# Seven logit differences and Strassen's products in the feed-forward stage of a fused attention and gating layer

## The diff under test

- The logits: only differences to component 0 are computed. GpSimd subtracts the f32 weights of component 0 from those of components 1 to 7 (`make_difference`), and the difference is the stationary operand. The running maximum begins at max(0, difference 1), on ScalarE. There are 56 pieces of 16 matmuls for each half of the tokens where there were 64.
- The component outputs: two components (p = 0 to 3, a "round") and the two halves of the tokens and of the features form 2x2 blocks. They are computed by Strassen's scheme in Winograd's form with 7 products of 8 matmuls where there were 8. VectorE makes four sums of the weight blocks for each round (`combine`) and, once, four of the token blocks (`token_sums`). Several products add into a PSUM tile that ScalarE has first copied to SBUF (`snap_...`); VectorE adds the copies to PSUM (`add_...`).
- The attention weights: they are written to DRAM and read back by a DMA that repeats each row over 64 partitions. 12 of the 32 units of weighing the values move to the q, k, v stage.
- The scores: each matmul has 32 output columns and writes one of four groups of 32 partitions; there are still 4 for each product tile.
- The output: the projection gives features on the partitions, as do the gate and the output in DRAM, so the gate's transposes are gone, and the bias is a per-partition scalar, so the 32 bias matmuls are gone. The host transposes x and the output. Four store buffers take the place of two.

Lines that are removed are mostly left out below.

```diff
--- before.py
+++ after.py
...
+    def difference(d):
+        return ring[:, 4 + d % 4]
+    def load_stage(e, d):
+        if d >= 2:
+            e.wait_ge(diff_ok, d - 1)
+        e.dma_start(out=stage[:, d % 2, :], in_=ws_h[(d // 7) * 8 + d % 7 + 1]).then_inc(st_in[d % 2], 16)
...
+    def spread(e, j):
+        if j >= 2:
+            e.wait_ge(p2_ok, j - 1)
+        s, r = j // 16, 2 * (j % 16)
+        e.dma_start(out=abuf[:, j % 2, :],
+                    in_=scr_h[s, r:r + 2, :].unsqueeze(1).broadcast_to((2, 64, 2048))).then_inc(ab_in[j % 2], 16)
...
@@ -244,125 +340,188 @@
...
         def score_matmuls(j):
-            c, n = j // 4, j % 4
             e.wait_ge(prod_ok, j + 1)
+            if j == 0:
+                e.wait_ge(tr_out, NT)
+            i = j % 16
             pj = prod[:, j % 2, :].rearrange("p (m b) -> p m b", m=NSEQ)
-            for bh in range(2):
-                i = bh * 32 + n * 8 + c
-                for mp in range(2):
-                    mm = e.matmul(aux_bank(mp), Zr[:, 126 - 2 * i:254 - 2 * i],
-                                  pj[:, 2 * mp:2 * mp + 2, bh * 256:bh * 256 + 256],
-                                  start=(j == 0 and bh == 0), stop=(j == 31 and bh == 1))
+            for g in range(4):
+                mm = e.matmul(aux_bank(j // 16)[32 * g:32 * g + 32, :], Zr[:, 30 - 2 * i:62 - 2 * i],
+                              pj[:, :, g * 128:(g + 1) * 128], start=(i == 0), stop=(i == 15))
             mm.then_inc(sc_pe, 1)
...
+        def select(oc, n, h, ps):
+            e.wait_ge(diff_ok, oc * 7 + n)
+            d = oc * 7 + n - 1
+            for q in range(2):
+                tok = h * 1024 + q * 512
+                for k in range(KC):
+                    mm = e.matmul(ps[:, q * 512:(q + 1) * 512], difference(d)[:, k, :], xnT[:, k, tok:tok + 512],
+                                  start=(k == 0), stop=(k == KC - 1))
+            mm.then_inc(sel_pe, 1)
+        def select_read(oc, n, h):
+            if n == 1:
+                e.wait_ge(base_ok, oc * 2 + h + 1)
+            elif n < 7:
+                e.wait_ge(max_ok, max_step(oc, n, h))
+            else:
+                e.wait_ge(mask_ok, sel_step(oc, n, h))
+        def product(ps, stat, mov, first, done):
+            for q in range(2):
+                for k in range(KH):
+                    mm = e.matmul(ps[:, q * 512:(q + 1) * 512], stat[:, k, :], mov[:, k, q * 512:(q + 1) * 512],
+                                  start=(first and k == 0), stop=(k == KH - 1), skip_group_check=not first)
+            mm.then_inc(done, 1)
...
+        X21 = xnT[:, KH:KC, 0:1024]
+        X22 = xnT[:, KH:KC, 1024:2048]
+        def first_products(r):
...
+            a, b = 24 + 2 * r, 25 + 2 * r
...
                 e.wait_ge(qkv_out, NQKV)
...
+            else:
+                e.wait_ge(c21_ok, r)
+            product(sA, weight(a)[:, 0:KH, :], X11, True, p1_pe)
+            if r:
+                if p == 1:
+                    select_read(oc, 1, 1)
+                elif p == 0:
+                    select_read(oc - 1, 6, 1)
                 else:
...
+        def product_6(r):
+            e.wait_ge(comb_ok, 4 * r + 4)
+            e.wait_ge(s1_ok, r + 1)
+            product(sA, comb[:, r % 2, 1], Tx[:, 1], False, p6_pe)
+        def product_5(r):
+            oc, p = r // 4, r % 4
+            if p == 0 and oc:
+                select_read(oc - 1, 7, 1)
+            elif p == 1:
+                e.wait_ge(c12_ok, r)
+            elif p:
+                select_read(oc, 2 * p - 1, 1)
+            product(sC, comb[:, r % 2, 0], Tx[:, 0], True, p5_pe)
+        def product_3(r):
+            e.wait_ge(s5_ok, r + 1)
+            product(sC, comb[:, r % 2, 3], X22, False, p3_pe)
+        def product_7(r):
+            e.wait_ge(u2_ok, r + 1)
+            product(sA, comb[:, r % 2, 2], Tx[:, 2], False, p7_pe)
+        def product_4(r):
+            e.wait_ge(u3_ok, r + 1)
+            weight_wait(e, 25 + 2 * r)
+            product(sA, weight(25 + 2 * r)[:, KH:KC, :], Tx[:, 3], False, p4_pe)
+        def short_round(oc):
+            r = 4 * oc
+            first_products(r)
+            if oc:
+                select_read(oc - 1, 7, 0)
+            else:
+                e.wait_ge(dif_ok, 2)
+            select(oc, 1, 0, sD)
+            product_6(r)
+            product_5(r)
+            product_7(r)
+            product_3(r)
+            e.wait_ge(c11_ok, r + 1)
+            select(oc, 1, 1, sB)
+            product_4(r)
+        def long_round(oc, p):
+            r = 4 * oc + p
+            first_products(r)
+            if p == 1:
+                select_read(oc, 1, 0)
+            else:
+                select_read(oc, 2 * p - 1, 0)
+            select(oc, 2 * p, 0, sD)
+            product_6(r)
+            product_5(r)
+            e.wait_ge(c11_ok, r + 1)
+            select(oc, 2 * p, 1, sB)
+            product_3(r)
+            product_7(r)
+            select_read(oc, 2 * p, 0)
+            select(oc, 2 * p + 1, 0, sD)
+            product_4(r)
+            e.wait_ge(c12_ok, r + 1)
+            select(oc, 2 * p + 1, 1, sC)
...
         for c in range(2, NC):
             for comp in range(3):
...
+                weight_wait(e, c * 3 + comp)
                 for tb in range(4):
...
+                    if c == 2 and 1 <= at <= 8:
+                        score_matmuls(at - 1)
+                    elif c > 2 and at == 0:
+                        score_matmuls(4 * c - 1)
+                    if at >= 9:
+                        score_matmuls(4 * c + at - 9)
+        score_matmuls(31)
+        for oc in range(NC):
+            if oc == 0:
+                e.wait_ge(tx_ok, 4)
+            short_round(oc)
+            for p in range(1, 4):
+                long_round(oc, p)
+        for u in range(16):
+            proj_matmuls(u)
...
+        def snap_s1(r):
+            if r:
+                e.wait_ge(c22_ok, r)
+            e.wait_ge(p1_pe, r + 1)
+            e.copy(out=s_in, in_=sA[:]).then_inc(s1_ok, 1)
+        def snap_u2(r):
+            if r:
+                e.wait_ge(c12_ok, r)
+            e.wait_ge(p6_pe, r + 1)
+            e.copy(out=u_in, in_=sA[:]).then_inc(u2_ok, 1)
+        def snap_s5(r):
+            e.wait_ge(c11_ok, r + 1)
+            e.wait_ge(p5_pe, r + 1)
+            e.copy(out=s_in, in_=sC[:]).then_inc(s5_ok, 1)
+        def snap_u3(r):
+            if r:
+                e.wait_ge(c22_ok, r)
+            e.wait_ge(p7_pe, r + 1)
+            e.copy(out=v_in, in_=sA[:]).then_inc(u3_ok, 1)
+        def evict_c21(r):
...
+                e.wait_ge(pick_ok, sel_step(oc - 1, 7, 0))
+            e.wait_ge(p4_pe, r + 1)
+            col = COL_CMP + oc * 8 + 2 * p + 1
+            e.activation(Cb[:, 0, :], sA[:], AF.Identity, bias=bt[:, col:col + 1]).then_inc(c21_ok, 1)
+        def base_max(oc, h):
...
+                e.wait_ge(mask_ok, sel_step(oc - 1, 7, h))
+            e.wait_ge(sel_pe, sel_step(oc, 1, h))
+            e.activation(Mx[:, h, :], (sD, sB)[h][:], AF.Relu,
+                         bias=bd[:, oc * 8 + 1:oc * 8 + 2]).then_inc(base_ok, 1)
...
+        def token_sums():
...
+            e.tensor_tensor(out=Tx[:, 0], in0=X12, in1=X11, op=ALU.subtract).then_inc(tx_ok, 1)
+            e.tensor_tensor(out=Tx[:, 2], in0=X22, in1=X12, op=ALU.subtract).then_inc(tx_ok, 1)
+            e.wait_ge(tx_ok, 2)
+            e.tensor_tensor(out=Tx[:, 1], in0=Tx[:, 2], in1=X11, op=ALU.add).then_inc(tx_ok, 1)
+            e.wait_ge(tx_ok, 3)
+            e.tensor_tensor(out=Tx[:, 3], in0=X21, in1=Tx[:, 1], op=ALU.subtract).then_inc(tx_ok, 1)
...
+        def combine(r):
...
+                e.wait_ge(p7_pe, r - 1)
+                e.wait_ge(p3_pe, r - 1)
...
+            e.tensor_tensor(out=S[:, 2], in0=a1, in1=b1, op=ALU.subtract).then_inc(comb_ok, 1)
+            e.wait_ge(comb_ok, 4 * r + 2)
+            e.tensor_tensor(out=S[:, 1], in0=b2, in1=S[:, 2], op=ALU.subtract).then_inc(comb_ok, 1)
+            e.wait_ge(comb_ok, 4 * r + 3)
+            e.tensor_tensor(out=S[:, 3], in0=a2, in1=S[:, 1], op=ALU.subtract).then_inc(comb_ok, 1)
+        def add_c11(r):
...
+            dst = Cb[:, 0, :] if p else Fg[:, oc, 0:1024]
+            if p == 1:
+                e.wait_ge(pick_ok, sel_step(oc, 1, 0))
+            elif p:
+                e.wait_ge(pick_ok, sel_step(oc, 2 * p - 1, 0))
+            e.wait_ge(s1_ok, r + 1)
+            e.wait_ge(p2_pe, r + 1)
+            e.scalar_tensor_tensor(out=dst, in0=sB[:], scalar=bt[:, col:col + 1], in1=s_in,
+                                   op0=ALU.add, op1=ALU.add).then_inc(c11_ok, 1)
...
+        def add_c22(r):
...
+            if p:
...
+            e.wait_ge(u3_ok, r + 1)
+            e.wait_ge(s5_ok, r + 1)
+            e.scalar_tensor_tensor(out=Cb[:, 1, :], in0=v_in, scalar=bt[:, col:col + 1], in1=s_in,
+                                   op0=ALU.add, op1=ALU.add).then_inc(c22_ok, 1)
+        def base_mask(oc, h):
+            if oc:
...
```

(240 more changed lines are left out.)

488 lines of the change are left out of this document (216 added, 272 removed).

## What the kernel has to compute

```python
xn = layernorm(x)                                  # over the 1024 features
# attention over the 4 positions of the sequence, for each batch column and head
q, k, v = split(xn @ Wqkv.T + bqkv)
attn = softmax(scale * einsum('bnd,bmd->bnm', q, k))   # the mask is zero everywhere for n = 4
s = einsum('bnm,bmd->bnd', attn, v) @ Wproj.T + bproj
# feed-forward: for each of 1024 outputs, 8 selector logits and 8 component outputs
logits = (einsum('bsi,ki->bsk', xn, sel_w) + sel_b).reshape(b, s, o, 8)
comp_outputs = einsum('bsi,noi->bsno', xn, comp_w) + comp_b
f = the component output whose logit is the largest    # hard one-hot mask
x = x + s * silu(f)
```

## Where the time went without the edit

| quantity | value |
|---|---|
| median of 3 runs | 1226.78 us (1226.6 to 1227.32) |
| span of the profiled execution, slowest core | 1224.2 us (cores: 1222.8 to 1224.2) |
| TensorE busy | 1186.7 us, 97%, 5664 matmuls |
| VectorE busy | 651.4 us, 53% |
| ScalarE busy | 329.1 us, 27% |
| GpSimd busy | 109.0 us, 9% |
| chain that ended last | PE 91%, DVE 4%, DMA 3% |
| DMA | 68.20 MB in 16 engines, mean 56 GB/s |
| granted TensorE clock | 0.998 to 0.999 of full on every core |

### Profiler output for the unedited kernel

How to read it: one execution, slowest core, us unless ns; L and a number is a source line. 1 busy time by engine, 2 the same in 40 slices (tenths; PEclk the granted TensorE clock), 3 DMA queues, 4 the chain that set the end, 5 groups by cost and what they waited for, 6 DMA issues and landing times.

```text
span 1224.2 us, 15585 instructions; the slowest of 8 cores (1222.8 to 1224.2 us)
## 1 busy us (share of the span) xinstructions
PE 1186.7 (97%) x5664; PEld 544.8 (45%) x5664; DVE 651.4 (53%) x597; ACT 329.1 (27%) x420; POOL 109.0 (9%) x179
## 2 busy tenths in 40 slices
PE   3899999999999999999999999999999999999997
PEld 1444444444444444444444444444444444444443
DVE  6625222256636663666466546645663666366466
ACT  3642333222223223222322332232223222321100
POOL 4015000000000000000000000000000000010000
PEclk9999999999999999999999999999999999999999
DMA  9441222122222222222222222322222223225177
GB/s 241 106 61 27 35 30 31 27 35 43 37 42 35 35 35 35 35 38 40 39 40 35 35 35 35 41 38 38 41 35 35 35 35 43 36 42 86 38 248 250
DMA packets 30208, 68.20 MB, mean 56 GB/s; under 512 B 3379, under 2 KB 3507, under 8 KB 30134
## 3 DMA queue, kind: packets, MB, share of 16 engines
q0 software_dynamic: 23040, 41.95, 24.0%
q1 hardware_dynamic: 7094, 25.26, 6.3%
HBM read 100.75 MB, written 8.39 MB: 89 GB/s over the span
## 4 chain that ended last, share of the span: by engine, by line
PE 91%; DVE 4%; DMA 3%; issue 1%; ACT 0%; DVEq 0%; SPq 0%; ACTq 0%
PE slot L280 71%; PE slot L242 13%; DMA out<-abuf 3%; PE aux L293 2%; PE aux L253 2%; DVE abuf L566 1%; DVE abuf L570 1%; DVE prod L493 1%; PE aux L300 1%; PE slot L319 1%; DMA xt<-x 1%; PE aux L234 0%; DVE xnT L484 0%; DVE bn L470 0%; DVE bn L471 0%
## 5 line engine op out<-in xcount | busy, mean ns | idle before, releaser
L280 PE MATMUL slot<-xnT,ring 128*128 128x512 bf16 x4096 | 904.3, 379 | 1.2 <-DVE Mx L535 1.2
L280 PEld LDWEIGHTS slot<-xnT,ring 128*128 128x128 bf16 x4096 | 400.1, 98 | 481.6 <-issue 2.2
L405 ACT ACTIVATE Cb<-slot,bt 128x1024 bf16<-128x1024 f32 x112 | 124.8, 1114 | 611.7 <-PE slot L280 611.7
L532 DVE SCALAR_TENSOR_TENSOR mask<-slot,bt,Mx 128x1024 uint16<-128x1024 f32 x112 | 143.8, 1284 | 183.9 <-PE slot L280 183.2
L545 DVE COPY_PREDICATED Fs<-mask,Cb 128x1024 bf16<-128x1024 uint16 x112 | 137.3, 1226 | 163.6 <-ACT Cb L405 163.6
L242 PE MATMUL slot<-xnT,ring 128*128 128x512 bf16 x768 | 173.3, 382 | 9.0 <-DVE xnT L484 9.0
L633 POOL DMA_DIRECT2D ring<-w x152 | 80.4, 531 | 992.1 <-PE slot L280 800.4
L535 DVE SCALAR_TENSOR_TENSOR Mx<-slot,bt,Mx 128x1024 f32<-128x1024 f32 x112 | 143.8, 1284 | 12.1 <-DVE mask L532 0.5
L242 PEld LDWEIGHTS slot<-xnT,ring 128*128 128x128 bf16 x768 | 74.8, 98 | 98.5 <-issue 11.9
L493 DVE TENSOR_TENSOR prod<-qk 128x2048 bf16<-128x2048 bf16 x32 | 45.1, 1424 | 123.2 <-PE aux L253 118.3
L413 ACT CAST abuf<-aux 128x512 bf16<-128x512 f32 x128 | 73.2, 579 | 0.0
(11 more groups left out here) (48 smaller groups left out, 247.2 us busy)
## 6 DMA issues: line engine op xcount, KB each, us to landing
ring<-w POOLq DMA_DIRECT2D x152, 256.0 KB, 4.3
xt<-x SPq DMA_DIRECT2D x16, 512.0 KB, 9.2
xre<-x SPq DMA_DIRECT2D x16, 512.0 KB, 6.3
out<-abuf SPq DMA_DIRECT2D x16, 512.0 KB, 4.2
wpb<-wp POOLq DMA_DIRECT2D x8, 256.0 KB, 10.8
bt<-btab SPq DMA_DIRECT2D x1, 76.0 KB, 8.8
smd<-brow SPq DMA_DIRECT2D x1, 4.0 KB
hml<-P SPq DMA_DIRECT2D x1, 4.0 KB
```

Of the source, the lines that this page charges most:

```text
L280: mm = e.matmul(ps[:, q * 512:(q + 1) * 512], weight(i)[:, k, :], xnT[:, k, tok:tok + 512], start=(k == 0), stop=(k == KC - 1))
L405: e.activation(dst, slot[(2 * h + 1) % 3][:], AF.Identity, bias=bt[:, col:col + 1]).then_inc(c_out, 1)
L532: e.scalar_tensor_tensor(out=mask[:, n % 2, :], in0=ps[:], scalar=bt[:, col:col + 1], in1=Mx[:, half, :], op0=ALU.add, op1=ALU.is_gt).then ...
```

## Timing with the edit

Run time went down by 3.5%.

The changed kernel takes 1183.52 us (median of 4 runs, 1182.33 to 1186.14) where the kernel before takes 1226.69 us beside it: a ratio of 0.9652, 95% interval 0.9637 to 0.9666. It is 3.5% faster, and the 1087 us that were forecast lie 96.5 us lower, outside the range of 1066 to 1125.

A forecast was written before the change was run, and what follows sets the result against it. The prediction took TensorE to bound the kernel: 1226.8 - 144 (matmuls) - 7 (transposes) - 17 (score groups) + 28 (short rounds, token sums, further waits) = 1087 us, 8 in 10 between 1066 and 1125.

The forecast's parts named there:

- TensorE bounds the kernel, and what is removed there comes off the end: Whole kernel: TensorE sets the time, so removed matmuls shorten it one for one if other engines keep up; 144 us.
- The forecast's removals: On TensorE: 672 matmuls for 144 us, gate transposes for 7 us, score matmuls in column groups for 17 us.
- short rounds: Feed-forward: after the fourth product the next round waits for ScalarE's copy, 1.5 us eight times, adding 12 us.
- token sums: Four sums of token blocks hold VectorE some 10 us while score matmuls wait for products, adding 6 us.
- Score matmuls in four column groups, 17 us: 128 score matmuls write separate column groups; 20 us go if four run together, none if not; 17 us taken.
- The clock: On TensorE: matmuls were priced at full clock, 0.214 us each, with no term for a lower clock.
- VectorE just keeps up, GpSimd's subtractions may slow it: Fullest long round: VectorE's some 24 us fits within 25.7 us of matmuls; GpSimd beside it widens the range upward.
- The further waits: Other TensorE waits in 32 rounds and at the seams, adding 10 us in all.
- The strongest way to be slower: exposed copies: Product order fails to hide four copies in each of 32 rounds: about 179 us, ending at 1256 us; slower had chance 0.04.

## Looking back

### Why the prediction was right in direction and wrong in size

**The main cause.** The kernel became faster because TensorE has 800 fewer matmuls and runs another 128 in groups of four; that is by count, as no run puts a part of them back. It became only 43 us faster, and not the 140 us forecast, because each DMA that spreads softmax weights over the partitions had a pattern whose slowest dimension was 2. Such a DMA ran on two of the 16 DMA engines. One of 512 KB took 18 to 21 us to land with another under way; VectorE waited 71.7 us for them in the q, k, v stage, TensorE waited 70.9 us for the products behind that, and its granted clock was 0.73 of full between 160 and 252 us. With each of the two rows in a DMA of its own, whose slowest dimension is 64, and nothing else changed, a row landed in 5.0 us and the kernel took 1094.15 us: 89 us of the 96.5 us of error.

**TensorE bounds the kernel, and what is removed there comes off the end.** Right where TensorE stays fed. The forecast counted 672 matmuls of 0.214 us (144 us) and 7 us of transposes. With the spreads in time, the kernel is 1226.5 - 1094.15 = 132.4 us faster than before; the forecast said 140. With GpSimd's subtractions cut short as well it was 151 us faster. The forecast's removals are 168 us, so 17 us of waits and clock are left against them there, where the forecast added 12 for short rounds and 6 for token sums.

**Score matmuls in four column groups, 17 us.** Right: four of them take 0.34 us where a sequence takes 0.85, that is 32 x 0.51 = 16 us. On the Trainium skill's page "TensorEngine Tiling (Array Packing)", section "Key Properties", different tiles can run their loads and matmuls in parallel; the trace agrees with 0.34 us for four.

**Short rounds, 12 us; token sums, 6 us.** Right, to 2 or 3 us: TensorE waits 10.8 us in eight short rounds for the copy of the fourth product (1.4 us at most each). The four sums take 2.3 us each, and the wait for the product behind them was 5.7 us at most, also once spreads are in time. Left out was the clock behind that wait: the next groups of eight matmuls took 3.59 and 2.51 us where they take 1.90 us.

**The step that failed: the spread DMAs were given no term at all.** The forecast priced what the move of the spreads takes from TensorE and left out how long the DMA that replaces them takes to land and who waits for it. Twelve units of weighing now stood ahead of products in VectorE's fixed order, with two buffers, so one late DMA in each unit sets the pace: a pair in 20 us is 10 us a unit, 40 us for the four units of a chunk, against 21 us of matmuls in that chunk (96 x 0.214). With only the 14 spreads ahead of the feed-forward stage split by row, the kernel took 1114.53 us, so these cost 69 us, and the 18 in the feed-forward rounds 20 us; there TensorE waited 18.6 us for a VectorE sum (`add_c11`) that came late, behind 4 us of wait for a spread and another 4 us that GpSimd's subtractions added to two of VectorE's sums. It is not the number of DMAs: with two DMAs for each spread but a slowest dimension of 4, TensorE still waited 25.7 us and the kernel took 1118.72 us. The DMA engines as a whole were only 22% busy in that stretch, so it was not their sum that was short. The Trainium skill, "DMA: Bandwidth & Descriptors", section "Rules for kernel authors", says that "an outermost dim of size c < 16 — e.g. a leading zero-stride broadcast of c copies — confines the whole DMA to at most c engines". The trace agrees. In 30 us in which only spreads of slowest dimension 2 moved, the 16 DMA engines were 13% busy on average (two of 16) at 53 GB/s; with 4 it was 25% (four of 16) at 97 GB/s. The counts of small packets fit 2, 4 and 16 engines for slowest dimensions 2, 4 and 64. Landing took 18 to 21 us, 8 to 15 us and 5.0 us.

**The clock.** The forecast took full clock, as before. TensorE waited up to 29.2 us at a stretch, and its granted clock then stood at the lower of its two levels, where eight matmuls took 3.59 us and not 1.90. The profiled executions of the kernel as changed and of that with spreads by row differ by 92.1 us of span, of which 63.7 us are the wait for products and 18.6 us the wait for the late sum; 10 us are left. The clock accounts for about that: in the stretches at half clock TensorE was busy 38 us in the kernel as changed and 15 us in the other, and half of such busy time is what the clock cost, an estimate of 19 and 7 us.

**VectorE just keeps up, GpSimd's subtractions may slow it.** Half right: it was named as what widens the range and not priced. The pick (the copy over the kept output) took 1425 ns on average where it took 1226 before, most of them still 1.22 us and some up to 6.04 us, and a sum of a weighing unit took 3.12 us beside a subtraction where it takes 1.23 us alone. With the subtraction cut to 64 of 1024 columns (the rest of the weight differences left out) and spreads by row, the time fell from 1094.15 to 1075.7 us, 18.5 us, and TensorE's 12.5 us of waits for the copy of the fifth product were gone. The Trainium skill, "GPSIMD Engine Reference", section "8. Key points", has GpSimd contend with VectorE's instructions that have two SBUF inputs; the trace agrees for these sums, whose inputs are both in SBUF. The further waits were put at 10 us in all; this one alone was larger.

**The strongest way to be slower: exposed copies.** It did not come: TensorE waited 12.7 us for the copy of product 5 and 10.8 us for that of product 4, and for the other three copies of a round (products 1, 6 and 7) not at all, where four exposed copies in each round would have been 179 us.

### What to carry to other kernels

When work moves from TensorE to a DMA, the DMA gets its own line in the sum: its time to landing, how many buffers it has, and what stands behind its reader in that engine's order. Look at the slowest dimension of both access patterns, since a broadcast of two rows with the rows outermost landed some four times later than the same bytes with 64 partitions outermost. VectorE had 25% to spare on average once the spreads were in time, and still TensorE waited for it: GpSimd's subtractions stretched single passes from 1.2 to as much as 6 us, and a mean of 1.4 us hides that.

### What the runs showed of the hardware that was not expected

- A 512 KB spread with slowest dimension 2 took 18 to 21 us with another under way, at 53 GB/s and 13% of 16 DMA engines; with 4 (two DMAs of 256 KB), 8 to 15 us, at 97 GB/s and 25%; as two of 256 KB with 64, 5.0 us each.
- The granted clock averaged 0.73 over 92 us in which TensorE was busy 43.46 us, and was 1.00 over the same stage when it was busy 64.51 of 66 us.
- GpSimd's f32 subtraction of 128x1024 took 2.37 us in the median and up to 3.42 us; VectorE's sum beside it took 3.12 us in place of 1.23, and a pick up to 6.04 us in place of 1.22.
